# A 4.2 MB output store moved from the first to the third chunk of the second half

### What does this kernel compute?

```
h = einsum('bdc,cid->bci', x, W1) + b1            # W1 (64, 128, 512)
h = relu((h - m1) * (g1 * rsqrt(v1 + 1e-5)) + be1)
y = einsum('bci,cdi->bcd', h, W2) + b2            # W2 (64, 512, 128)
y = (y - m2) * (g2 * rsqrt(v2 + 1e-5)) + be2
out = sigmoid(transpose(y, (0, 2, 1)))            # (512, 512, 64)
```

### What was edited?

The four stores of the first half's last output tile move from the second tile of the second half's first chunk (groups 9, 11, 13 and 15) to the first tile of its third chunk (groups 0, 2, 4 and 6). In the second half, the load of the first pair of shift rows moves behind the wait for the third chunk's last packed group, just ahead of the x loads that follow it, and GpSimd's turning of these rows moves from ahead of group 4 to ahead of group 8 of the fourth chunk.

```diff
@@ -326,12 +326,14 @@
-                    if j == 2:
+                    if half == 0 and j == 2:
                         load_rows(half, 0)
                     if is_loaded(half, 0, j + 1):
                         for p in range(PIECES):
                             load_kept(0, j + 1, p)
                     sp.wait_ge(x_packed, packs[half, j, LAST_T, LAST_G])
+                    if half > 0 and j == 2:
+                        load_rows(half, 0)
                     for p in range(PIECES):
                         load_x(half, j + 1, LAST_T, p)
@@ -403,7 +405,7 @@
-                        if j == LAST_J and g == GC:
+                        if j == LAST_J and g == (GC if half == 0 else 2 * GC):
                             turn_rows(half, 0)
                         pack(half, j, 0, g)
@@ -656,6 +658,9 @@
                     def of_first_tile(g):
                         rest_of_first(g)
                         store_kept_early(half, j, g)
+                        if half > 0 and j == 2 and g < 2 * PIECES and g % 2 == 0:
+                            store(half - 1, LAST_J, LAST_T, g // 2)
@@ -665,9 +670,6 @@
-                        if first and half > 0 and g >= GROUPS - 2 * PIECES and g % 2 == 1:
-                            store(half - 1, LAST_J, LAST_T, (g - LAST_G) // 2 + PIECES - 1)
```

### What did one profiled run look like?

How to read it: one execution, slowest core, us unless ns; L and a number is a source line. 1 busy time by engine, 2 the same in 40 slices (tenths; PEclk the granted TensorE clock), 3 DMA queues, 4 the chain that set the end, 5 groups by cost and what they waited for, 6 DMA issues and landing times.

```text
span 707.2 us, 14794 instructions
## 1 busy us (share of the span) xinstructions
PE 667.3 (94%) x5892; PEld 661.2 (93%) x5892; DVE 492.8 (70%) x828; ACT 412.5 (58%) x612; POOL 412.3 (58%) x322
## 2 busy tenths in 40 slices
PE   2989999999998999999999999899999999999992
PEld 1979999999998999999998999899999999999992
DVE  2559967576474789898966655455558889898972
ACT  1546546546676766666665544344467666667662
POOL 1758787788798527270605688688888716271200
PEclk9999999999999999999999999999999999999997
DMA  9899998999948859898999889868884749898587
GB/s 318 250 292 352 325 343 318 367 345 314 359 154 293 269 211 387 339 393 312 350 394 373 330 312 413 344 222 333 291 349 156 239 167 386 336 393 320 225 335 296
DMA packets 98084, 221.08 MB, mean 313 GB/s; under 512 B 5664, under 2 KB 77024, under 8 KB 77536
## 3 DMA queue, kind: packets, MB, share of 16 engines
q1 hardware_dynamic: 86256, 136.14, 55.8%
q10 hardware_dynamic: 11760, 83.99, 29.6%
HBM read 136.09 MB, written 84.02 MB: 311 GB/s over the span
## 4 chain that ended last, share of the span: by engine, by line
PE 78%; DMA 11%; DVE 3%; POOL 2%; ACT 1%; SPq 1%; issue 1%; ACTq 0%; POOLq 0%
PE bank L486 28%; PE bank L472 26%; PE bank L434 13%; PE bank L450 11%; DMA raw<-L_rec_W 5%; DMA slot<-r_x 4%; DVE raw L746 2%; DMA out<-slot 2%; POOL packed L382 1%; DVE h L737 1%; POOL raw L370 1%; SPq L246 1%; ACT h L604 0%; ACT wt L583 0%; POOL packed_third L382 0%
## 5 line engine op out<-in xcount | busy, mean ns | idle before, releaser
L472 PE MATMUL bank<-turned,wt 128*128 128x128 f32 x2048 | 274.8, 278 | 3.1 <-ACT turned L567 2.4
L472 PEld LDWEIGHTS bank<-turned,wt 128*128 128x128 f32 x2048 | 252.1, 194 | 5.3 <-ACT turned L567 4.3
L382 POOL COPY packed<-slot 128x512 f32<-128x512 f32 x168 | 196.7, 1175 | 90.8 <-PE bank L434 46.1
L486 PE MATMUL bank<-wt,h 128*128 128x128 f32 x2048 | 246.0, 275 | 0.0
L486 PEld LDWEIGHTS bank<-wt,h 128*128 128x128 f32 x2048 | 237.0, 192 | 0.0
L567 ACT ACTIVATE turned<-bank 128x512 f32<-128x512 f32 x256 | 152.2, 595 | 117.2 <-PE bank L434 117.0
L737 DVE TENSOR_TENSOR h<-bank,h 128x512 f32<-128x512 f32 x192 | 132.1, 691 | 112.8 <-PE bank L472 112.8
L583 ACT ACTIVATE wt<-bank 128x512 f32<-128x512 f32 x192 | 113.6, 596 | 106.6 <-PE bank L450 99.3
L790 DVE TENSOR_TENSOR slot<-bank,spread 128x512 f32<-128x512 f32 x224 | 153.7, 690 | 28.2 <-PE bank L486 25.8
L610 ACT ACTIVATE slot<-slot 128x1024 f32<-128x1024 f32 x112 | 115.3, 1052 | 42.0 <-DVE slot L790 41.4
L370 POOL TENSOR_TENSOR raw<-raw,s2t 128x1024 f32<-128x1024 f32 x40 | 75.4, 1901 | 79.0 <-DMA raw<-L_rec_W 79.0
(11 more groups left out here) (57 smaller groups left out, 203.2 us busy)
## 6 DMA issues: line engine op xcount, KB each, us to landing
slot<-r_x SPq DMA_DIRECT2D x64, 1024.0 KB, 10.2
out<-slot ACTq DMA_DIRECT2D x56, 1024.0 KB, 7.8
raw<-L_rec_W SPq DMA_DIRECT2D x80, 256.0 KB, 6.7
kept_w<-wt ACTq DMA_DIRECT2D x16, 1024.0 KB, 5.9
wt<-kept_w SPq DMA_DIRECT2D x16, 1024.0 KB, 4.8
raw<-L_rec_W SPq DMA_DIRECT2D x28, 512.0 KB, 10.0
out<-spread ACTq DMA_DIRECT2D x8, 1024.0 KB, 7.5
spread<-L_rec_W SPq DMA_DIRECT2D x12, 512.0 KB, 12.0
```

What stands on the lines that cost most here:

```text
L382: nc.gpsimd.tensor_copy(packed_of(half, j, t, g)[:, :, :], x_tile(half, t)[:, :, g * GC:(g + 1) * GC].rearrange("p d c -> p c d")).then_in ...
L472: mm = nc.tensor.matmul(mm_bank[g % MM_BANKS][:, c * P:(c + 1) * P], wt_c[:, g * GC + c, :], turned[g % 2][:, c, :], start=True, stop=True)
L486: mm = nc.tensor.matmul(mm_bank[g % MM_BANKS][:, c * P:(c + 1) * P], h[:, g * GC + c, t * P:(t + 1) * P], wt_c[:, g * GC + c, :], start=Tr ...
```

### How fast was the old version?

| | |
|---|---|
| time, median of 3 runs | 703.42 us (701.11 to 705.45) |
| profiled execution, its own time | 708.95 us |
| its span in the profile | 707.2 us |
| TensorE matmul busy | 667.3 us, 94% of the span |
| VectorE, ScalarE, GpSimd busy | 492.8, 412.5, 412.3 us |
| mean granted TensorE clock | 0.989 |
| DMA, mean over the span | 313 GB/s, 221.08 MB |
| issue to landing, median, an x piece of 1,024 KB | 10.2 us |
| the same, a store from a slot, 1,024 KB | 7.8 us |
| the same, a kept_w piece of 1,024 KB | 4.8 us |

### What happened to the run time?

New time over old: 1.0088, so slower.

| | before | after |
|---|---|---|
| time, median | 704.32 us (6 runs, 701.11 to 705.45) | 710.94 us (6 runs, 709.42 to 713.0) |
| ratio, 95% interval | | 1.0088 [1.0064, 1.0112] |
| profiled execution, its own time | 708.95 us | 710.78 us |
| its span | 707.2 us | 709.0 us |
| mean granted TensorE clock | 0.989 | 0.985 |

The change costs 6.6 us, 0.9%. First the slices of the kernel after, with the same columns as the earlier trace rows. The first two lie where the kernel before was short of matmuls, the others where the kernel after is.

A forecast was written before the change was run, and what follows sets the result against it. The prediction took TensorE to bound the kernel where the change acts, idle only when input comes late. A new loss of 7.9 us less 3.9 us won back made it 4.0 us slower: 707.0 us stated, between 700.5 and 711.5.

The forecast's parts named there:

- the lower clock: TensorE's granted clock falling around a wait: about 1.9 us again in the third chunk, on top of 6.0 us idle.
- The old wait: Second half's second chunk: TensorE idle 1.99 us for the late second input tile; with the clock's fall, 3.9 us won back.
- 36 missing matmuls: Between 440 and 460 us, slices hold 67 and 83 matmuls instead of 92 or 93: some 3.9 us at 107 ns each.
- The stores delay the third chunk's second input tile: Second half: the moved 4.2 MB make this just-in-time tile late, 6.0 us of TensorE idle, 7.9 us with the clock.
- The size of that delay: Third chunk's second input tile: 8.3 us from stores worth 9.9 us at 424 GB/s, the small rest fitting into gaps.
- The rest of the sum: Third chunk: 0.3 + 8.3 - 2.6 = 6.0 us idle, about 1.9 us for the clock; less 3.9 us won back, net 4.0.
- The buffers: Packed buffers between GpSimd and TensorE: they hide 2.6 us of GpSimd's wait for a late input tile.
- If both queues share evenly: Third chunk: stores issued with the loads on another queue; nearly all stored bytes pass before the last input piece.
- The way to the other side: Third chunk: loads served ahead of stores, delay under 2.3 us, TensorE sees none, 3.9 us kept: 699.5 us.
- The shift rows: Loaded behind the last store, just ahead of the fourth chunk's second input tile: 0 to 1 us more, counted as nothing.
- the net of 4.0: Whole kernel: 7.9 us lost in the third chunk less 3.9 us won back in the second, 4.0 us slower.

### Why was the prediction right in direction and mechanism, and too small in one term?

The change made the kernel 6.6 us slower (704.3 to 710.9 us). The main cause: the four moved stores, issued on ScalarE's queue while SyncE's queue loaded the third chunk's second input tile, made that tile land 10.3 us later. TensorE was idle for 7.9 us and lost 2.0 us more at the lower clock; 3.9 us came back where the stores had been.

- **The old wait, in the second chunk, goes and gives back 3.9 us.** Right. It was forecast from 36 missing matmuls. By the times at which SyncE issued its loads that stretch became 3.86 us shorter, and no wait is left in it.
- **The stores delay the third chunk's second input tile, and that wait is larger than the old one.** Right. With the four stores back in the first chunk and the rest of the change kept, the kernel took 705.3 us beside 704.4 before; with their bytes cut to 1/32, 701.2; with half the bytes, 703.6; with all bytes, 710.9.
- **The size of that delay, estimated as 8.3 us, was too small.** It was 10.3: GpSimd's wait for this tile went from 0.3 to 10.6 us. All 4.2 MB passed before the last input piece, and at 424 GB/s that is 9.9 us. The estimate took a part off for gaps in the DMA engines' work, as the shares before were 0.81 from 470 to 480 us and 0.72 from 480 to 490. In finer slices of that trace the gaps lie on the wrong side: 0.55 from 470.0 to 472.9 us, before the tile's loads were issued, then 0.69 for 2 us while they started, 0.99 to 1.03 from 475 to 484, and 0.00 from 487 to 489, with nothing of the tile left to move. The loads had left nothing to fit the stores into but that start, and with the stores beside them the start was no fuller (0.65 from 464.7 to 467.0 us).
- **The rest of the sum held.** The buffers hid 2.7 us (10.6 of wait at GpSimd, 7.9 at TensorE; 2.6 forecast), and the lower clock cost 2.0 us where 1.9 was forecast, though the wait was four times as long as the old one: 7.9 + 2.0 - 3.9 = 6.0 us, where the prediction had 6.0 + 1.9 - 3.9 = 4.0.
- **If both queues share evenly, nearly all stored bytes pass before the last input piece.** Shown for two streams of equal size. Input and stores of 4.2 MB each, issued from the same moment on two queues, landed together (491.1 and at most 490.9 us). With the stores issued on the loads' queue behind them, the inputs landed in at most 15.5 us instead of 24.5, the stores in up to 23.0 instead of 18.1, and the kernel took 702.6 us. The Trainium skill, "DMA: Bandwidth & Descriptors", section "Queues, rings and completion order", has each DMA engine take turns between the queues that have work, a packet at a time. The trace agrees with that rule: 24.5 us to landing beside the stores, 15.5 us ahead of them.
- **The way to the other side, loads served ahead of the stores, 699.5 us.** It did not occur on two queues. Forced by the order on one queue it gave 702.6 us, and with 1/32 of the bytes 701.2.
- **The shift rows, counted as nothing.** Right: 705.3 us [0.9983 to 1.0033 of before] with only them changed.

The sum itself was not carried through: 703.4 us and the net of 4.0 make 707.4, and 707.0 was stated. From there to the measured 710.9 us, 0.9 is the median before, which came out as 704.3 with more runs, 2.0 is the mis-sized delay, and 0.6 remains. The traces put the net at 6.1 us and the medians at 6.6; that half microsecond no trace explains.

### What carries over to other kernels?

Price a moved transfer by the deadline of the load that it will share the DMA engines with: what that load has in hand, less the bytes that pass before its last piece. Free DMA time counts only where it lies ahead of that deadline. A bulky store that may be late can go on the queue of the urgent load, behind it, as long as later loads on that queue can wait; on another queue it takes its share at once. In this kernel the later loads could nearly wait: putting the stores on the loads' queue saved 9.95 us in the stretch and cost 0.6 us in the next chunk.

### What did the runs show that had not been expected?

- The lower clock cost nearly the same after every wait. After waits of TensorE of 2.0 us (the kernel before), 2.5 us (the stores put back alone), 2.7 us (half the stored bytes) and 7.9 us (the kernel after) it cost 1.9, 1.9, 1.8 and 2.0 us, as the loss against a stretch without a wait, less the wait. Each time the half clock lasted only a few microseconds of matmuls. In this kernel a wait costs its clock penalty once, and making it longer adds only the wait.
- The clock can fall after the wait is over. In the kernel before, TensorE's wait ended at about 448.0 us, and from 448.0 to 448.5 us it did 5 matmuls at a granted clock of 1.00. Only then the clock fell: 0.71 from 448.5 to 449.0 us, 0.50 from 449.0 to 452.0. In the kernel after it fell while TensorE still waited (0.69 from 488 to 491 us).
- With half the bytes in as many packets (576), the stores still ended together with the inputs beside them, as they did with all bytes: landed by 485.7 and 490.9 us at the latest, the inputs at 486.1 and 491.1. Smaller packets did not get the stores through ahead of the inputs.
- Moving the four stores to the loads' queue freed TensorE in the third chunk as fully as cutting their bytes to 1/32: from the load of the second chunk's second input tile to that of the fourth chunk's weights the two kernels take 68.79 and 68.78 us, with no wait in either. The medians differ by 1.3 us (702.6 and 701.2): 0.6 of it is lost in the fourth chunk, where later loads queued behind the stores, and the rest no trace explains.
